# Attention and top-2 experts on one core: routing steps packed into fewer slots, gate and up in three fp32r products, another order of silu and exp

## The edit

Routing and experts move to earlier slots: F0 goes from 20 to 17, the first scatter from slot 10 to slot 7, and the second layernorm, router, rank and table of a tile run within the four slots that follow its attention. The softmax weights of the two experts, which were computed per tile, are computed once for all tiles near the end. The product of gate and up, one fp32 matmul per block, becomes three in fp32r: rows and weights are each split into a rounded part and a remainder, and remainder x rounded, rounded x remainder and rounded x rounded are summed in PSUM. The weights are split once (ScalarE copies, GpSimd subtracts), the rows in each slot (ScalarE copies, VectorE subtracts). In odd mixed slots silu runs ahead of exp, in even ones behind it, and in even ones TensorE does gate and up last. The biases are loaded per expert ahead of the centring, and y_in takes the memory of a_sb.

```diff
-    F0 = 5 * KT
+    F0 = 4 * KT + 1
     SLOTS = F0 + PAIRS + 4
...
+        wgu_lo = sb("wgu_lo", [P, E, 2 * M], F32R)
+        wgu_hi = sb("wgu_hi", [P, E, 2 * M], F32R)
...
+        y_in = a_sb[:, :, :, :, :].rearrange("p n b h j -> p (n b h j)").rearrange("p (n k a d) -> p n k a d", k=KT, a=2, d=D)
...
             def load_expert(e):
+                wgu_last = wgu_lo[:, e, :].bitcast(F32)
                 sp.dma_start(wgu[:, e, 0:M], Wg[e]).then_inc(wgu_sem[e], 16)
                 sp.dma_start(wgu[:, e, M:2 * M], Wu[e]).then_inc(wgu_sem[e], 16)
-                sp.dma_start(wgu_last[:, e, 0:M], Wg[e, D - 1:D, :].partition_broadcast(P)).then_inc(wgu_sem[e], 16)
-                sp.dma_start(wgu_last[:, e, M:2 * M], Wu[e, D - 1:D, :].partition_broadcast(P)).then_inc(wgu_sem[e], 16)
+                sp.dma_start(wgu_last[:, 0:M], Wg[e, D - 1:D, :].partition_broadcast(P)).then_inc(wgu_sem[e], 16)
+                sp.dma_start(wgu_last[:, M:2 * M], Wu[e, D - 1:D, :].partition_broadcast(P)).then_inc(wgu_sem[e], 16)
+
+            def load_bias(e):
+                sp.wait_ge(wgu_sem[e], 64)
+                sp.dma_start(wgu[D - 1:D, e, 0:M], bg[e:e + 1, :]).then_inc(wgu_sem[e], 16)
+                sp.dma_start(wgu[D - 1:D, e, M:2 * M], bu[e:e + 1, :]).then_inc(wgu_sem[e], 16)
...
+                if 2 <= s < E + 2:
+                    load_bias(s - 2)
...
                 wait(pe, "T_done", n - 1)
+                if n >= 2 and T_USES[n - 2][0] == "r":
+                    pe.wait_ge(S["xlo_done"], T_USES[n - 2][1] + 1)
...
             def gate_up(j):
                 if j == 0:
-                    pe.wait_ge(S["bias_loaded"], 32)
+                    pe.wait_ge(S["wgu_split"], E)
                     pe.wait_ge(S["wo_loaded"], 16)
                 pe.wait_ge(S["T_done"], T_AT["r", j] + 1)
+                pe.wait_ge(S["xlo_done"], j + 1)
                 for i in range(2):
+                    e = expert[2 * j + i]
+                    hi, lo = (w[:, bass.ds(e, 1), :].rearrange("p a m -> p (a m)") for w in (wgu_hi, wgu_lo))
+                    x_hi, x_lo = (x[:, j % 2, i * P:(i + 1) * P] for x in (xrT_hi, xrT_lo))
                     wait(pe, "h_done", 2 * j - 1 + i)
-                    mm(G_ps[i][:, :], xrT[:, j % 2, i * P:(i + 1) * P],
-                       wgu[:, bass.ds(expert[2 * j + i], 1), :].rearrange("p a m -> p (a m)"),
-                       start=True, stop=True).then_inc(S["gu_ready"], 1)
+                    mm(G_ps[i][:, :], x_lo, hi, start=True, stop=False)
+                    mm(G_ps[i][:, :], x_hi, lo, start=False, stop=False)
+                    mm(G_ps[i][:, :], x_hi, hi, start=False, stop=True).then_inc(S["gu_ready"], 1)
...
-                if k == 0 and 2 <= t <= NT + 1:
-                    router(t - 2)
-                if k == 2 and 2 <= t <= NT + 1:
-                    rank(t - 2)
+                if k == 2 and 1 <= t <= NT:
+                    router(t - 1)
+                if k == 3 and 1 <= t <= NT:
+                    rank(t - 1)
                 if 0 <= s - F0 - 2 < PAIRS:
                     hidden_T(s - F0 - 2)
                 if 1 <= s <= G:
                     probs_T(s - 1)
                 if 0 <= s - F0 < PAIRS:
                     rows_T(s - F0)
-                if 0 <= s - F0 - 1 < PAIRS:
+                late = s % 2 == 0 and s < G
+                if 0 <= s - F0 - 1 < PAIRS and not late:
                     gate_up(s - F0 - 1)
-                if 0 <= s - F0 < PAIRS:
-                    load_experts(s - F0)
+                    load_experts(s - F0) if s - F0 < PAIRS else None
...
                 if k == 2 and t + 1 < NT:
                     x_T(t + 1)
                 if 1 <= s <= G:
                     attn(s - 1)
-                if k == 3 and 1 <= t <= NT:
+                if k == 1 and 1 <= t <= NT:
                     x2_T(t - 1)
                 if s in PIECE:
                     piece(*PIECE[s])
                 if 0 <= s - F0 - 2 < PAIRS:
                     down(s - F0 - 2)
+                if 0 <= s - F0 - 1 < PAIRS and late:
+                    gate_up(s - F0 - 1)
+                    load_experts(s - F0)
...
             def rows_evac(j):
                 ps = bank_of("r", j)
                 wait(act, "gu_ready", 2 * (j - 1))
-                copy(xrT[:, j % 2, :], ps[:, 0:2 * P]).then_inc(S["T_done"], 1)
+                copy(xrT_hi[:, j % 2, :], ps[:, 0:2 * P]).then_inc(S["T_done"], 1)
+
+            def round_weights(e):
+                act.wait_ge(S["wgu_centred"], e + 1)
+                copy(wgu_hi[:, e, :], wgu[:, e, :]).then_inc(S["wgu_rounded"], 1)
...
-                if k == 1 and 2 <= t <= NT + 1:
-                    top_exp(t - 2)
...
-                if s + 1 < G:
+                silu_first = s % 2 == 1 and s > F0
+                if s + 1 < G and not silu_first:
                     exp(s + 1)
-                if 0 <= s - F0 - 1 < PAIRS:
+                if 0 <= s - F0 - 1 < PAIRS and (silu_first or s >= G):
                     silu(s - F0 - 1)
+                if k == 1 and 1 <= t <= NT:
+                    norm2(t - 1)
+                    x2T_evac(t - 1)
                 if k == 2 and t + 1 < NT:
                     xT_evac(t + 1)
-                if k == 3 and 1 <= t <= NT:
-                    x2T_evac(t - 1)
                 if s in PIECE:
                     piece_evac(*PIECE[s])
-                if k == 2 and 1 <= t <= NT:
-                    norm2(t - 1)
+                if s + 1 < G and silu_first:
+                    exp(s + 1)
+                if 0 <= s - F0 - 1 < PAIRS and not silu_first and s < G:
+                    silu(s - F0 - 1)
+                if 4 <= s < E + 4:
+                    round_weights(s - 4)
+                if s == SLOTS - KT:
+                    top_exp()
...
             def centre(e):
-                pool.wait_ge(wgu_sem[e], 64)
-                gp.tensor_tensor(wgu[:, e, :], wgu[:, e, :], wgu_last[:, e, :], ALU.subtract).then_inc(S["wgu_centred"], 1)
+                pool.wait_ge(wgu_sem[e], 96)
+                gp.tensor_tensor(wgu[0:D - 1, e, :], wgu[0:D - 1, e, :], wgu_lo[0:D - 1, e, :].bitcast(F32), ALU.subtract
+                                 ).then_inc(S["wgu_centred"], 1)
+
+            def split(e):
+                pool.wait_ge(S["wgu_rounded"], e + 1)
+                gp.tensor_tensor(wgu_lo[:, e, :], wgu[:, e, :], wgu_hi[:, e, :].bitcast(F32), ALU.subtract).then_inc(S["wgu_split"], 1)
...
-                if k == 1 and 1 <= t <= NT:
+                if k == 0 and 1 <= t <= NT:
                     ln2_pow(t - 1)
-                if k == 3 and t + 2 < NT:
+                if k == 1 and t + 2 < NT:
                     ln1_pow(t + 2)
-                if 2 <= s < E + 2:
-                    centre(s - 2)
-                if 0 <= s - 2 * KT - 2 < NT * KT:
-                    scatter(*divmod(s - 2 * KT - 2, KT))
-                if k == 3 and 3 <= t <= NT:
+                if 3 <= s < E + 3:
+                    centre(s - 3)
+                if 5 <= s < E + 5:
+                    split(s - 5)
+                if 0 <= s - KT - 3 < NT * KT:
+                    scatter(*divmod(s - KT - 3, KT))
...
-            def route_w(t):
-                at = t * 5
-                dve.wait_ge(S["top_exp"], t + 1)
-                V.tensor_reduce(den_a[:, :], top_e[:, :, :], AX_X, ALU.add)
-                V.tensor_tensor(den_b[:, :], top_e[:, :, 0], top_e[:, :, 1], ALU.add).then_inc(S["w_step"], 1)
...
+            def weights_d():
+                V.tensor_tensor(top_d[:, :, :, :], top[:, :, :, :], top[:, :, :, 0:1].to_broadcast([P, NT, KT, 8]), ALU.subtract
+                                ).then_inc(S["top_ready"], 1)
+
+            def weights():
+                dve.wait_ge(S["top_exp"], 1)
+                V.tensor_reduce(den_a[:, :, :], top_e[:, :, :, :], AX_X, ALU.add)
+                V.tensor_tensor(den_b[:, :, :], top_e[:, :, :, 0], top_e[:, :, :, 1], ALU.add).then_inc(S["w_step"], 1)
...
+            def rows_lo(j):
+                dve.wait_ge(S["T_done"], T_AT["r", j] + 1)
+                wait(dve, "gu_ready", 2 * (j - 1))
+                V.tensor_tensor(xrT_lo[:, j % 2, :], T_ps[T_AT["r", j] % 2][:, 0:2 * P], xrT_hi[:, j % 2, :].bitcast(F32), ALU.subtract
+                                ).then_inc(S["xlo_done"], 1)
...
-                if k == 0 and 2 <= t <= NT + 1:
-                    route_top(t - 2)
-                if k == 2 and 2 <= t <= NT + 1:
-                    slots(t - 2)
+                if 0 <= s - F0 < PAIRS:
+                    rows_lo(s - F0)
+                if k == 3 and 1 <= t <= NT:
+                    slots(t - 1)
                 if s < G:
                     sums(s)
                 if k == 0 and 1 <= t <= NT:
                     x1(t - 1)
-                if k == 1 and 2 <= t <= NT + 1:
-                    route_pick(t - 2)
-                if k == 1 and 1 <= t <= NT:
                     ln2(t - 1)
```

(102 more changed lines are left out.)

## The computation

```python
# x (16, 256, 128), ctx_768 (16, 64, 96); fp32
def _L0_xattn_ref(x, context, Wq, Wk, Wv, Wout, bout):      # 8 heads of 64
    ...
    sim = jnp.einsum('bihd,bjhd->bhij', q, k) * SCALE
    attn = jax.nn.softmax(sim, axis=-1)
    out = jnp.einsum('bhij,bjhd->bihd', attn, v).reshape(b, n, HEADS * DIM_HEAD)
    return out @ Wout + bout

def _L0_ffn_ref(residual, W_router, W_gate, b_gate, W_up, b_up, W_out, b_out):   # E = 8, M = 256, TOP_K = 2
    router_probs = jax.nn.softmax(jnp.einsum('bsd,de->bse', residual, W_router), axis=-1)
    top_k_probs, top_k_idx = jax.lax.top_k(router_probs, TOP_K)
    top_k_probs = top_k_probs / (jnp.sum(top_k_probs, -1, keepdims=True) + 1e-08)
    ...
    gate = jax.nn.silu(jnp.einsum('bsd,edm->ebsm', residual, W_gate) + b_gate[:, None, None, :])
    up = jnp.einsum('bsd,edm->ebsm', residual, W_up) + b_up[:, None, None, :]
    expert_out = jnp.einsum('ebsm,emd->ebsd', gate * up, W_out) + b_out[:, None, None, :]
    return jnp.einsum('bse,ebsd->bsd', expert_weights, expert_out)

x = x + _L0_xattn_ref(_layernorm(x, axis=-1), ctx_768, ...)
x = x + _L0_ffn_ref(_layernorm(x, axis=-1), ...)
```

## Where the time went without the edit

| | before |
|---|---|
| median time of 3 runs (lowest, highest) | 351.23 us (351.09, 353.54) |
| the profiled execution: time, span | 354.83 us, 353.0 us |
| busy PE, DVE, ACT, POOL | 274.4, 215.0, 170.5, 202.9 us |
| matmuls of gate and up, G_ps (busy) | 71.4 us |
| issues of indirect transfers, POOL (busy) | 71.2 us for returns, 32.8 and 30.8 us for scatters |
| chain that ended last | PE 40%, DVE 19%, issue 10%, DMA 9%, ACT 8% |

### One profiled run, no edit

The page is one execution under the profiler, slowest core; times in us unless marked ns, Lnnn a source line. Parts: engine busy times, 40 slices in busy tenths (PEclk is TensorE's granted clock), DMA queues, the critical chain, the costliest instruction groups (busy, mean ns, idle before and its releaser), DMA issues.

```text
span 353.0 us, 6405 instructions
## 1 busy us (share of the span) xinstructions
PE 274.4 (78%) x1440; PEld 187.9 (53%) x1440; DVE 215.0 (61%) x828; ACT 170.5 (48%) x325; POOL 202.9 (57%) x239
## 2 busy tenths in 40 slices
PE   4987887988778779989998977989577999994000
PEld 4754564655456546655665755666354667663000
DVE  0436776878797893878587676574523233332396
ACT  2244546364533657975979655655133354542000
POOL 4102666486848756456876687777777546456000
PEclk9999999999999999999999999999899899998555
DMA  7008795825040431240252132141333332110696
GB/s 192 17 0 209 198 205 156 226 69 130 30 104 24 110 92 42 59 114 30 68 127 70 33 112 69 48 124 58 88 109 98 95 88 79 32 35 24 209 305 200
DMA packets 49257, 35.99 MB, mean 102 GB/s; under 512 B 6626, under 2 KB 46200, under 8 KB 49221
## 3 DMA queue, kind: packets, MB, share of 16 engines
q1 hardware_dynamic: 40644, 25.05, 27.8%
q0 software_dynamic: 4352, 8.43, 7.6%
q10 hardware_dynamic: 4224, 2.10, 2.0%
HBM read 18.15 MB, written 11.64 MB: 84 GB/s over the span
## 4 chain that ended last, share of the span: by engine, by line
PE 40%; DVE 19%; issue 10%; DMA 9%; ACT 8%; POOL 5%; SPq 5%; DVEq 2%; POOLq 0%; ACTq 0%
PE G_ps L487 9%; PE O_ps L403 6%; PE Y_ps L506 4%; PE S_ps L380 4%; PE T_ps L497 3%; PE T_ps L367 3%; PE T_ps L370 3%; DMA b_sb<-bs 3%; DVE x_all L987 3%; DVE x_all L982 2%; POOL expert_rows_scratch L722 2%; PE T_ps L477 2%; POOL token_rows_scratch L739 2%; DMA expert_rows_scratch<-xn_b,slot 2%; SPq L247 2%
## 5 line engine op out<-in xcount | busy, mean ns | idle before, releaser
L739 POOL DMA_INDIRECT token_rows_scratch<-y_sb,xr x72 | 71.2, 988 | 35.5 <-issue 19.6
L487 PE MATMUL G_ps<-wgu,xrT 128*128 x144 | 71.4, 620 | 0.0
L713 POOL TENSOR_TENSOR probs<-probs,r_inv 128x512 f32<-128x512 f32 x32 | 33.6, 1051 | 45.4 <-DVE r_inv L829 45.0
L938 DVE TENSOR_TENSOR h_sb<-G_ps,g_act 128x256 f32<-128x256 f32 x72 | 29.0, 422 | 41.5 <-ACT g_act L616 41.3
L403 PE MATMUL O_ps<-b_sb,pT 128*128 128x128 f32 x256 | 36.1, 284 | 12.0 <-ACT pT L576 12.0
L506 PEld LDWEIGHTS Y_ps<-wo,hT 128*128 128x128 f32 x288 | 37.2, 192 | 14.9 <-issue 14.2
L621 ACT COPY hT<-T_ps 128x512 f32<-128x512 f32 x36 | 21.0, 584 | 49.6 <-PE T_ps L497 49.6
L403 PEld LDWEIGHTS O_ps<-b_sb,pT 128*128 128x128 f32 x256 | 31.2, 191 | 21.3 <-ACT pT L576 16.4
L948 DVE TENSOR_TENSOR y_sb<-Y_ps,bo_all 128x128 f32<-128x128 f32 x72 | 17.7, 286 | 36.8 <-issue 28.7
L506 PE MATMUL Y_ps<-wo,hT 128*128 x288 | 38.1, 275 | 1.1 <-DVE y_sb L948 1.1
L722 POOL DMA_INDIRECT expert_rows_scratch<-xn_a,slot x32 | 32.8, 1024 | 6.6 <-issue 6.3
(11 more groups left out here) (140 smaller groups left out, 449.4 us busy)
## 6 DMA issues: line engine op xcount, KB each, us to landing
xr<-expert_rows_scratch SPq DMA_DIRECT2D x72, 64.5 KB, 1.9
b_sb<-bs SPq DMA_DIRECT2D x32, 128.0 KB
y_in<-token_rows_scratch SPq DMA_DIRECT2D x8, 512.0 KB, 5.1
x_all<-in_x_dram SPq DMA_DIRECT2D x8, 256.0 KB, 4.4
xn_b<-xn_a SPq DMA_DIRECT2D x8, 256.0 KB, 2.7
out_dram<-x_all ACTq DMA_DIRECT2D x8, 256.0 KB, 4.3
token_rows_scratch<-y_sb,xr POOLq DMA_INDIRECT x72
wgu<-in_L_ffn_W_gate_dram SPq DMA_DIRECT2D x8, 128.0 KB, 3.3
```

What stands on the lines that cost most here:

```text
L487: mm(G_ps[i][:, :], xrT[:, j % 2, i * P:(i + 1) * P], wgu[:, bass.ds(expert[2 * j + i], 1), :].rearrange("p a m -> p (a m)"), start=True, ...
L713: gp.tensor_tensor(probs[:, g % 4, :, :], probs[:, g % 4, :, :], r_inv[:, g % 2, :].unsqueeze(2).to_broadcast([P, H, J]), ALU.mult).then_i ...
L739: gp.indirect_dma_start(results, bass.IndirectOffsetOnAxis(ap=xr[:, j % NXR, i, D:ROW].bitcast(U32), axis=0), y_sb[:, j % 3, i, :], None, ...
L938: V.tensor_tensor(h_sb[:, j % 2, i, :], G_ps[i][:, M:2 * M], g_act[:, i, :], ALU.mult).then_inc(S["h_done"], 1)
```

## A guess before measuring

It took ScalarE and GpSimd to bound mixed slots, GpSimd alone those after the last attention slot, TensorE the end; 351 - 15 + 7 - 6 - 2 - 8 + 4 + 2 = 333 us, 80% range 319 to 348.

## On the chip

Slower: a run takes 3.7% more time than it did.

The changed kernel takes 368.45 us (median of 4 runs, 364.24 to 371.07) against 352.38 us (4 runs, 351.09 to 361.38): a ratio of 1.0373 with a 95% interval of 1.0262 to 1.0484, 13 us slower.

The account below looks back on a forecast made before the run.

Parts of the forecast that it names:

- Waits within the packed layernorm and routing slots, +2 us: Packed layernorm and routing slots: steps waiting on each other were allowed to add 2 us in all.
- Three GpSimd-bound slots go, -15 us: After the last attention slot: starting experts three slots earlier removes three slots set by GpSimd, 5.1 us each, 15 us.
- Three attention slots become mixed, +7 us: Three attention slots, estimated at 5 us each, take on expert work as mixed slots of about 7.7 us, adding 7 us.
- One GpSimd subtraction for each of eight experts, +4 us: Early slots: splitting weights for fp32r adds a GpSimd subtraction of about 1 us per expert, 4 us in all.
- One table load less in the mixed slots and the top-two exps gone, -8 us: ScalarE drops a 1.28 us load per mixed slot, -6 us over 12 slots; top-two exps leave the slots, -2 us.
- fp32r products, -8 us: Last 18 slots, bound by TensorE: six fp32r products take 1.3 us, 0.43 us less per slot, saving 8 us.
- The quarter that was assumed: Gate and up on TensorE: each fp32r product was assumed to take a quarter of an fp32 one; no row showed it.
- The prediction's other side: Strongest other way: fp32r products at half fp32 time and packed steps waiting, 370 us; slower by over 1% given 0.08.

## Afterwards

### Why the prediction was wrong

The forecast was 333 us from about 351; measured were 368 against 352. The main cause is the packing of layernorm and routing into the four slots behind each tile. It lengthens ten attention slots, those between the 5th and the 15th of GpSimd's 32 normalisations counted from 0, by 14 to 15 us, and with it alone removed the kernel took 359.93 us instead of 368.45. The forecast had the packing's three terms (waits, slots saved at the end, slots that become mixed) at -6 us together; by the same stretches they are +9.9 us with fp32 products and +7.1 with fp32r ones. So 13 to 16 us of the gap of 31 to 34 lie there, some 8 in the order of silu and exp, and 6 to 10 in fp32r with its preparation. Mixed slots are those with attention and experts. Term by term:

- **"Waits within the packed layernorm and routing slots, +2 us": this step failed.** It was an allowance, not read from a row. Measured: the ten slots became 15.0 us longer with fp32 products (47.7 to 62.7 us) and 14.2 us with fp32r products (52.8 to 67.0 us). Every engine works through its list in order, and the attention of the next groups stands in the same lists behind the packed steps. Scores that need nothing of the layernorm waited for it on TensorE; VectorE's wait for scores went from 9.0 us in the kernel before to 17.4 us in this stretch. Behind the waits TensorE's granted clock fell, to 0.80 on average in the changed kernel's ten slots where the kernel before had 1.00. A part of the 14 to 15 us is work that the packing moves forward.
- "Three GpSimd-bound slots go, -15 us": nearly right. From normalisation 31 to the end the packing gives back 12.0 us (fp32) or 14.4 us (fp32r), although GpSimd stood for 5.97 us there, waiting for the last tile's variance.
- "Three attention slots become mixed, +7 us": the size is right, 6.9 us (115.4 to 122.3) and 7.3 us (116.8 to 124.1) from normalisation 15 to 31, but only 4.0 and 6.0 us of it lie in those three slots (normalisations 17 to 20); the rest lies in slots that were mixed before.
- "One GpSimd subtraction for each of eight experts, +4 us": right in the early slots, 5.1 and 4.3 us with ScalarE's rounding copies. The rows are split in the expert slots only; from normalisation 15 to 31 fp32r took another 1.4 and 1.8 us.
- "One table load less in the mixed slots and the top-two exps gone, -8 us": wrong where it was priced. With order and single weights changed alone the kernel took 354.85 us against 355.05 us, and the mixed stretch was no shorter. A load less on ScalarE does not shorten the pair of slots. In the packed kernel the old order, with gate and up in its old place on TensorE, costs far more: 385.06 us against 368.45 us. Why the two differ so was not tested.
- "fp32r products, -8 us": the mechanism was right, the size off. One fp32r product takes 0.23 to 0.24 us of the chain where an fp32 one takes 0.86 us, about 27%. Six take 1.41 us and not 1.3, and fewer than 18 slots at the end run at TensorE's pace, eleven in the chains of the kernels with the alternating order and fp32 products and fifteen in the changed one: the end gained 4.0 us in the packed kernel and 1.6 us in the unpacked one. Against its preparation fp32r was a loss, by the spans of the profiled executions 6.2 us without packing and 2.4 us with it, where the forecast had a gain of 4: without packing and with the alternating order the kernel took 354.85 us with fp32 products (the kernel before 355.05) and 359.93 us with fp32r ones (the kernel before 352.1).

The quarter that was assumed fits what the Trainium skill says: its page FP8 and Floating Point Precision, section TensorE Precision Notes, says that true fp32 goes through the array in four passes; the 0.86 and 0.24 us here are 3.6 to 1.

The prediction's other side came to 370 us, near the 368 measured, but that is luck. It needed fp32r products at half the time of fp32 ones, for 23 of its 37 us, and they took about a quarter; its 14 us for packed steps that wait on each other were 2 us for each of eight tiles, where 14 to 15 us arose in ten slots.

The rival that GpSimd's weight subtractions for fp32r crowd the early slots was ruled out as the main cause: without any of these the packed kernel's ten slots still took 62.7 us. The low clock is part of what packing costs, and its share is not settled. Extra matmuls that kept the granted clock at 1.00 from 30 to 130 us, where it had been 0.75 to 0.91, shortened the ten slots by 4.2 us, but took 6.9 us of the chain there themselves. So the clock is worth about 4.2 us or more and, by an estimate from these two numbers, up to 11.

What stays open is the share of each packed chain, and of waits, low clock and work moved forward. With the layernorm spread out again and the routing left packed, the ten slots took 59.8 us, between 52.8 and 67.0, which suggests that both chains count. But that kernel also begins its experts at another slot, and its mixed slots became longer for a reason that was not found.

### What to carry to other kernels

In a software pipeline whose engines work through their lists in order, a step placed so close to its producer that it has to wait delays everything listed behind it, also what does not depend on it. Before pulling stages together, write down for every engine what stands behind the first instruction that will wait, and price the chain from its rows (here 6 us from the attention sum at 40.1 to the transposes at 46.1) against the slot it has to fit in (4.8 us before, 47.7 us for ten). A stage at the end that gets shorter by whole slots can be paid for where those steps go: here the end gained 12 to 14 us and the slots ahead of it lost some 22.

### What the runs showed of the hardware

TensorE's granted clock fell to 0.50 (1.2 GHz) while TensorE waited 1.66 us for the packed layernorm, ahead of its transposes at 46.06 us; in the ten slots none of its waits was longer than 2.14 us. It stayed there until shortly before 56 us although TensorE was then busy all the time, so a short wait cost again in the next slots: two score matmuls took 1.71 us instead of 0.86. The kernel before showed 1.00 from 30 to 230 us. The two levels agree with the Trainium skill's page TensorE: Matmul & The Clock Gate (section What's actually happening), which gives 1.2 GHz for an idle and 2.4 GHz for a busy array.

A VectorE instruction on eight numbers took 2.92 us. VectorE's timeline of the changed kernel, the table's steps:

```profile
86.78 0.16 DVE L960 TENSOR_SCALAR exp_at<-t_exp 1x8 int32<-1x8 f32 x1
86.86 2.92 DVE L961 TENSOR_TENSOR c_left<-avail,c_blk 1x8 f32<-1x8 f32 x1
89.70 0.20 DVE L962 TENSOR_REDUCE t_sum<-t_prod 1x8 f32<-1x64 f32 x1
```

and GpSimd's at the same time:

```profile
86.45 1.00 POOL L752 DMA_INDIRECT expert_rows_scratch<-xn_b,slot  x1 [0.30 <-issue]
87.48 1.05 POOL L743 TENSOR_TENSOR probs<-probs,r_inv 128x512 f32<-128x512 f32 x1
88.48 1.26 POOL L762 TENSOR_TENSOR wgu_lo<-wgu,wgu_hi 128x512 fp32r<-128x512 f32 x1
```

It ends at 89.78 us, just as GpSimd's weight subtraction ends at 89.74; at 114.55 us, with GpSimd at an indirect transfer, the same instruction took 0.15 us. The Trainium skill, page SBUF — State Buffer, section Who interferes with whom, says that a VectorE instruction with two SBUF inputs contends with a GpSimd instruction that reads SBUF, and that the ports they share are an exclusive lock. The rows agree; no run here took the GpSimd work away under that instruction alone. In the packed kernel with fp32 products, without that weight subtraction, this instruction took 0.15 us at 83.67 us, with GpSimd at an indirect transfer, but another two-input one of the table took 1.74 us and ended at 83.43, just as GpSimd's normalisation ended at 83.34. So two-input work on GpSimd may also hold a chain of tiny VectorE steps.
